# Ten idle TensorE matmuls before the first scores of the first attention

## The chip, the cores and the metric

The kernel runs on the eight cores of one Trainium2 chip. Each core works alone: no core waits for another. The metric is the device time in microseconds of the slowest core, from one launch. "Before" is the kernel without the change.

## The reference

The input x is 4 x 1024 x 256 (batch, sequence, width), float32. Four layers follow one another, each as `x = x + layernorm(layer(layernorm(x)))`:

```
L0 attention: q, k, v = x @ Wq, x @ Wk, x @ Wv   (16 heads of 16)
              p = softmax(q . k / 4) over the keys
              x + (p . v) @ Wout
L0 ffn:       10 gates, top 2 of the softmax, 8 experts of 256 x 256 with bias, weighted sum
L1 attention: 16 heads for q, one shared head of 16 for k and v
L1 ffn:       FFT over the width, a sparse complex 256 x 256 product, inverse FFT, plus bias
```

The change lies at the start of the L0 attention.

## The kernel before, in words

A core has one batch entry of 1024 tokens with its own 512 rows first; two cores share a batch entry. In the first attention it computes all 1024 queries. The work is cut into eight halves `r`: four groups of four heads, times two chunks of 512 queries. A half takes eight steps `s`, one for each 128 keys.

A float32 value is held as a high and a low part (float32r), and the products of both parts are stacked along the contraction axis of one matmul: 48 rows for a head, and 50 with the two rows that bring the maximum. `q_stack` and `k_stack` hold these stacks. Most of them are made by storing pieces to DRAM (`q_rows`, `k_rows`) and loading them back in another layout.

The softmax needs the maximum of each query over all keys before its exponentials. So each half goes through the kernel twice. In the first pass (`unit_half`, L890) TensorE makes plain scores, VectorE takes the maximum with a minus sign (`minus_max`, L828), transposes it, and GpSimd splits it into a high and a low part (L816, L818). These go to DRAM (`store_max`, L789) and come back as two more rows of `q_stack` (`load_max`, L799, four loads). In the second pass (`scores`, L936) the matmul subtracts the maximum by these rows, ScalarE takes the exponential (L868), and TensorE multiplies with the values (`weigh`, L912). Both passes run beside each other: while half `r` is in its second pass, the first pass of half `r + 1` is done in its steps 0 to 4 and the start of half `r + 2` in steps 5 to 7.

Periods -2 and -1 have first passes only, filled with the projections (`piece`, `direct`, `values`, all of them matmuls at L578). After the last `values` product TensorE comes to `scores(0, 0, 0)`, which waits for the loads of the first maxima (`max_loaded`).

Every engine works through its own instructions in the order in which they are written. SP issues nearly all DMAs, in one queue. Around the change its order is: store and load the maxima of half 0; store the last k piece (L287); load the k stack (L310) and the q stack (L300) of half 2; store the last two q pieces (L287, six DMAs); then, in period 0, store and load the maxima of half 1, load the k stack of group 3 and the q stacks of the halves 3 to 7.

`self.raw` counts ScalarE's copies of the projected pieces out of PSUM (L537); the pieces use the banks 4 and 5 in turn (`RING_BANK` is 4). The scores also start in bank 4 (`ST_BANK`). Two older places already run matmuls whose results nobody reads: six at the very start (`keep_warm`, L571) and 14 ahead of the second attention (L1886).

Of the kernel before, what the change touches and what calls it, by code (L numbers as in the profile page):

```python
# [27 lines left out]
B, S, D, H = 4, 1024, 256, 16  # L28
# [30 lines left out]
def ge(engine, semaphore, value):  # L59

    if value > 0:
        engine.wait_ge(semaphore, value)
# [254 lines left out]
class FirstProjection:  # L317
# [6 lines left out]
    PIECES = (("k", 0, 0), ("k", 0, 1), ("q", 0, 0), ("k", 1, 0), ("q", 1, 0), ("k", 1, 1), ("q", 0, 1), ("q", 1, 1))  # L324
    FIRST_DIRECT = 3
    WARM, WARM_BANK = 6, 7
    DVE_TILES = 2
    VALUES = ((0, 0), (1, 0), (0, 1), (1, 1))
    WEIGHT = {"k": 0, "q": 1, "v": 2}
# [138 lines left out]
    def normal_tiles(self, dve, c):  # L468
        m = self.m
        dve.wait_ge(self.rstd_ready, c + 1)  # L470
        for t in range(self.DVE_TILES):
            i = CHUNK * c + t
# [17 lines left out]
    def scalar(self, act):  # L490
        m, sig, io = self.m, self.sig, self.io
        act.dma_start(m.ident[:, :], io["ident"]).then_inc(sig.ident_loaded, 16)
        act.wait_ge(self.rstd_ready, 1)
        for t in range(self.DVE_TILES, CHUNK):
            self.normal_tile(act, 0, t)
        self.weight_rows_high(act, 0)
        self.split_x(act, 0)
        act.wait_ge(self.rstd_ready, 2)
        for t in range(self.DVE_TILES, CHUNK):
            self.normal_tile(act, 1, t)  # L500
# [49 lines left out]
    def tensor(self, pe):  # L550
        m, sig = self.m, self.sig
        pe.wait_ge(sig.constants_set, 1)
        for _ in range(self.WARM):
            self.keep_warm(pe)
        pe.wait_ge(sig.ident_loaded, 16)
        for c in range(CHUNKS):
            for t in range(CHUNK):
                if t < self.DVE_TILES:
                    pe.wait_ge(self.xln_dve, self.DVE_TILES * c + t + 1)
                else:  # L560
                    pe.wait_ge(self.xln_act, (CHUNK - self.DVE_TILES) * c + t + 1 - self.DVE_TILES)
                for k in range(KC):
                    ins = pe.transpose(m.psum[:, self.XT_BANK + KC * c + k, t * P:(t + 1) * P],
                                       m.xln0[c][:, t, k * P:(k + 1) * P], m.ident[:, :])
            ins.then_inc(self.xt_full, 1)
        for n in range(self.FIRST_DIRECT):
            self.direct(pe, n)

    def keep_warm(self, pe):
        m = self.m  # L570
        pe.matmul(m.psum[:, self.WARM_BANK, :], m.warm[:, 0:P], m.warm, start=True, stop=True)  # L571

    @staticmethod
    def products(pe, dst, left, right):
# [101 lines left out]
class Attention:  # L676
# [203 lines left out]
    def tensor(self, pe):  # L880
        m = self.m

        def unit_half(r, unit, index, slot, half, kh):
            side, pair, t = unit // self.SIDE, unit // QT % HPS, unit % QT
            if kh == 0:
                ge(pe, self.item_done, index - 1)
            if kh == 0 and side == 0:
                self.before.wait_loaded(pe, half, pair, t)
            rows = slice(side * ROW_TILE, side * ROW_TILE + ROWS)
            ins = pe.matmul(m.psum[:, self.S_BANK + 2 * slot + kh, :],  # L890
                            self.queries(rows, half, pair, slice(t * P, (t + 1) * P)),
                            self.keys(rows, half, pair, slice(kh * 512, (kh + 1) * 512)), start=True, stop=True)
            if kh == 1:
                ins.then_inc(self.item_full, 1)

        def out_item(r):
            if r < self.halves - 1:
                pe.wait_ge(self.exp_done, r * KT * HG + self.OUT_PLACE - self.ST_BANKS + 1)
            pe.wait_ge(self.zt_ready, r)
            if r == self.halves:  # L900
                self.hooks.wait_out_bank(pe)
            for t in range(QT):
                ins = pe.transpose(m.psum[:, self.out_bank(r), t * P:(t + 1) * P],  # L903
                                   self.zt[(r - 1) % 2][:, t * P:(t + 1) * P], m.ident[:, :])
            ins.then_inc(self.out_full, 1)

        def weigh(r, s):
            pe.wait_ge(self.exp_done, r * KT * HG + HG * (s + 1))
            if s == 0:
                ge(pe, self.zt_ready, r)  # L910
            for h in range(HG):
                ins = pe.matmul(m.psum[h * VW:(h + 1) * VW, self.PV_BANK, :], self.values(r, s, h),  # L912
                                self.probs[s % self.P_SLOTS][:, h, :], start=(s == 0), stop=(s == KT - 1),
                                tile_position=(0, h * VW))
            ins.then_inc(self.pv_done, 1)

        def scores(r, s, at):
            i, h = s * HG + at, self.BLOCK_AT[at]
            if i == 0:
                pe.wait_ge(self.max_loaded[r % 2], self.MAX_LOADS * (r // 2 + 1))  # L920
            if r == 0 and i == 0:
                self.before.wait_free(pe)
            if r == 0 and i == 2:
                self.before.wait_values(pe)
            bank, depth = self.st_bank(r, i)
            earlier = i + (i >= self.OUT_PLACE) - self.ST_BANKS
            if r == self.halves - 2 and i == self.NEXT_AT * HG:
                pe.wait_ge(self.item_done, self.starts[self.halves - 1])
            if depth > self.ST_BANKS:
                pe.wait_ge(self.exp_done, r * KT * HG + i - depth + 1)  # L930
            elif earlier == self.OUT_PLACE and r > 0:
                pe.wait_ge(self.out_done, r)
            else:
                ge(pe, self.exp_done, r * KT * HG + earlier + (earlier <= self.OUT_PLACE))
            rows = slice(h % 2 * ROW_TILE, h % 2 * ROW_TILE + ROWS + PARTS)
            pe.matmul(m.psum[:, bank, :], self.keys(rows, r, h // 2, slice(s * P, (s + 1) * P)),  # L936
                      self.queries(rows, r, h // 2, slice(0, HQ)), start=True, stop=True).then_inc(self.st_full, 1)

        for r in self.periods():
            on = 0 <= r < self.halves  # L940
            todo = self.ring(r)
            for s in range(KT):
                units = [x[1:] for x in todo if x[0] == s]
                half = r + 1 if s < self.NEXT_AT else r + 2
                for side in range(2):
                    for kh in range(2):
                        if on:
                            scores(r, s, 2 * side + kh)
                        if units:
                            unit_half(r, *units[side], half, kh)  # L950
                if s >= 1 and on:
                    weigh(r, s - 1)
                if s == 0 and 0 <= r - 1 < self.halves:
                    weigh(r - 1, KT - 1)
                if s == self.OUT_STEP and r > 0:
                    out_item(r)
                self.hooks.tensor(pe, self, r, s)
# [1155 lines left out]
```

## Time and profile before

| what | value |
|---|---|
| median of 3 runs | 479.48 us (476.78 to 480.18) |
| the profiled execution | 475.82 us |
| its span (slowest core, core 2) | 474.0 us |
| spans of the eight cores | 472.1 to 474.0 us |
| busy in core 2: TensorE matmul, VectorE, ScalarE, GpSimd | 418.7, 339.7, 262.0, 87.3 us |

The span runs from a core's first to its last instruction; the run's time is 1.8 us more. Times in the rows are microseconds from the start of the core's span. The profile has the spans of all eight cores, and rows of core 0 are used beside those of core 2.

### The profile page before, as it was taken

To read this page: it belongs to the slowest core of one execution; us is meant where nothing else is said; L and a number is where in the kernel's file an instruction comes from. 1 tells how busy PE (TensorE), PEld (TensorE's weight loads), DVE (VectorE), ACT (ScalarE), POOL (GpSimd) and SP (SyncE) were. 2 spreads that over 40 slices of the span, in tenths; PEclk is the share of its full clock that TensorE was granted. 3 is DMA by queue.
4 is the path that set the end of the run, shared out by engine and by line. 5 is a ranking of instruction groups with operands and counts; after the bars stand their busy time and mean duration, and the time that the engine had idled before them with its cause. 6 is when DMAs were issued, how large, how long until landed. Compare 5 with 4: busy or idle time off the path is not lost.

```text
span 474.0 us, 6207 instructions; the slowest of 8 cores (472.1 to 474.0 us)
## 1 busy us (share of the span) xinstructions
PE 418.7 (88%) x2248; PEld 212.5 (45%) x2248; DVE 339.7 (72%) x549; ACT 262.0 (55%) x505; POOL 87.3 (18%) x159
## 2 busy tenths in 40 slices
PE   6787949999999999999999898988999989999972
PEld 3554632333333333333436676764366433333321
DVE  4478636889888888985455876865688788995343
ACT  2533334777777778776782243136301577777850
POOL 6222210000040312310320334133000000101111
PEclk9599985999999999999999998999999999999995
DMA  6105527494010101040002000000000000000000
GB/s 179 26 25 120 120 86 145 126 160 110 15 50 1 50 3 47 6 111 6 0 1 79 0 2 0 1 1 1 1 0 5 0 6 0 6 1 6 12 24 11
DMA packets 17023, 18.28 MB, mean 39 GB/s; under 512 B 6022, under 2 KB 12704, under 8 KB 16992
## 3 DMA queue, kind: packets, MB, share of 16 engines
q1 hardware_dynamic: 16768, 17.81, 16.0%
q8 instruction: 18, 0.29, 0.3%
q14 instruction: 13, 0.11, 0.1%
q10 hardware_dynamic: 224, 0.07, 0.1%
HBM read 12.48 MB, written 5.24 MB: 37 GB/s over the span
## 4 chain that ended last, share of the span: by engine, by line
PE 62%; DVE 13%; ACT 12%; DMA 5%; issue 4%; POOL 2%; SPq 1%; ACTq 0%; POOLq 0%; DVEq 0%
PE psum L912 18%; PE psum L936 17%; ACT scratch L868 9%; DVE minus_max L828 5%; PE psum L578 4%; PE psum L890 4%; PE psum L1242 2%; PE psum L1244 2%; PE psum L1243 2%; PE psum L664 2%; PE psum L1198 2%; PE psum L903 1%; PE psum L1886 1%; DMA x_res<-in_x 1%; DMA q_stack<-q_rows 1%
## 5 line engine op out<-in xcount | busy, mean ns | idle before, releaser
L828 DVE TENSOR_REDUCE minus_max<-psum 128x1 f32<-128x1024 f32 x192 | 225.7, 1219 | 44.4 <-PE psum L890 43.8
L868 ACT ACTIVATE scratch<-psum 128x512 f32<-128x512 f32 x384 | 199.3, 606 | 73.7 <-PE psum L936 73.6
L936 PE MATMUL psum<-q_stack,k_stack 50*128 50x512 f32 x256 | 92.6, 466 | 16.9 <-ACT scratch L868 9.4
L912 PE MATMUL psum<-scratch,v_blocks 128*32 128x512 f32 x768 | 104.9, 618 | 2.6 <-ACT scratch L878 1.1
L890 PE MATMUL psum<-k_stack,q_stack 48*128 48x512 f32 x256 | 94.9, 475 | 5.3 <-DVE k_stack L107 3.8
L936 PEld LDWEIGHTS psum<-q_stack,k_stack 50*128 50x128 f32 x256 | 42.0, 193 | 87.3 <-ACT scratch L868 61.8
L936 PE MATMUL psum<-k_stack 50*128 50x512 f32 x128 | 42.9, 452 | 4.5 <-ACT scratch L868 3.3
L890 PEld LDWEIGHTS psum<-k_stack,q_stack 48*128 48x128 f32 x256 | 41.1, 193 | 11.4 <-issue 4.7
L890 PE MATMUL psum<-k_stack 48*128 48x512 f32 x128 | 43.1, 453 | 1.6 <-DVE k_stack L1685 1.1
L816 POOL TENSOR_TENSOR max_parts<-turned,zeros 128x32 fp32r<-128x32 f32 x12 | 3.0, 253 | 191.5 <-DVE turned L833 191.5
L1519 DVE SCALAR_TENSOR_TENSOR scratch<-psum,nb_t,scratch 128x256 f32<-128x256 f32 x64 | 27.0, 477 | 11.5 <-PE psum L1244 4.9
L936 PEld LDWEIGHTS psum<-k_stack 50*128 50x128 f32 x128 | 19.0, 184 | 35.6 <-ACT scratch L868 28.3
L912 PEld LDWEIGHTS psum<-scratch,v_blocks 128*32 128x32 f32 x768 | 15.5, 108 | 29.7 <-ACT scratch L868 19.2
L1242 PE MATMUL psum<-staging,q_stack 128*128 128x512 f32 x64 | 26.7, 418 | 0.0
L1244 PE MATMUL psum<-staging,q_stack 128*128 128x512 f32 x64 | 25.5, 399 | 0.0
L1243 PE MATMUL psum<-staging,q_stack 128*128 128x512 f32 x64 | 25.4, 398 | 0.0
L890 PEld LDWEIGHTS psum<-k_stack 48*128 48x128 f32 x128 | 18.5, 184 | 9.4 <-DVE minus_max L828 5.4
L99 ACT ACTIVATE expert_raw<-psum,row_signs_sb 112x512 fp32r<-112x512 f32 x14 | 9.5, 685 | 16.3 <-PE psum L578 8.7
L107 DVE SCALAR_TENSOR_TENSOR k_stack<-psum,row_signs_sb,expert_raw 112x512 fp32r<-112x512 f32 x12 | 8.9, 748 | 10.3 <-ACT expert_raw L99 10.2
L1835 POOL TENSOR_TENSOR spec_var<-spec_mv,eps_col 128x1 f32<-128x1 f32 x12 | 2.3, 192 | 70.5 <-DVE spec_mv L1915 70.5
L1615 PE MATMUL psum<-scratch 128*112 128x512 f32 x32 | 15.1, 603 | 0.2 <-DVE k_stack L107 0.2
L487 POOL TENSOR_TENSOR staging<-scratch,staging 128x512 fp32r<-128x512 f32 x8 | 10.3, 1288 | 25.8 <-ACT scratch L537 25.8
(183 smaller groups left out, 448.0 us busy)
## 6 DMA issues: line engine op xcount, KB each, us to landing
q_stack<-q_rows SPq DMA_DIRECT2D x14, 192.0 KB, 8.6
k_stack<-k_rows SPq DMA_DIRECT2D x18, 128.0 KB, 4.8
q_rows<-staging SPq DMA_DIRECT2D x9, 256.0 KB
expert_raw<-in_expert_w SPq DMA_DIRECT2D x8, 256.0 KB, 3.1
x_res<-in_x SPq DMA_DIRECT2D x4, 256.0 KB, 5.4
k_rows<-staging SPq DMA_DIRECT2D x4, 256.0 KB
scratch<-in_wq SPq DMA_DIRECT2D x1, 896.0 KB, 5.8
k_rows<-staging SPq DMA_DIRECT2D x4, 128.0 KB
```

Of the source, the lines that this page charges most:

```text
L487: pool.tensor_tensor(dst[:, LOW, b, :], self.m.piece_raw[n % 2], dst[:, HIGH, b, :].bitcast(F32), ALU.subtract).then_inc(self.low, 1)
L578: ins = pe.matmul(dst, left(a, k), right(b, k), start=(k == 0 and i == 0), stop=(k == KC - 1 and i == 2))
L828: dve.tensor_reduce(m.minus_max[:, par, unit:unit + 1], m.psum[:, bank:bank + 2, :], AX.XY, ALU.max, negate=True).then_inc(self.item_done, 1)
L868: act.activation(self.probs[s % self.P_SLOTS][:, h, :], m.psum[:, self.st_bank(r, i)[0], :], ACT.Exp, scale=SCALE).then_inc(self.exp_done, 1)
L890: ins = pe.matmul(m.psum[:, self.S_BANK + 2 * slot + kh, :], self.queries(rows, half, pair, slice(t * P, (t + 1) * P)), self.keys(rows, ha ...
L912: ins = pe.matmul(m.psum[h * VW:(h + 1) * VW, self.PV_BANK, :], self.values(r, s, h), self.probs[s % self.P_SLOTS][:, h, :], start=(s == 0 ...
L936: pe.matmul(m.psum[:, bank, :], self.keys(rows, r, h // 2, slice(s * P, (s + 1) * P)), self.queries(rows, r, h // 2, slice(0, HQ)), start= ...
L1242: pe.matmul(dst, self.x_high[par][:, k, t, :], high, start=(k == 0), stop=False)
L1243: pe.matmul(dst, self.x_high[par][:, k, t, :], low, start=False, stop=False)
L1244: ins = pe.matmul(dst, self.x_low[par][:, k, t, :], high, start=False, stop=(k == KC - 1))
L1519: dve.scalar_tensor_tensor(out=self.y[par][:, t, :], in0=m.psum[:, self.E_BANK + 2 * (s % 2) + t, half * D:(half + 1) * D], scalar=self.we ...
L1615: ins = pe.matmul(self.m.psum[StackRows.ROWS, self.Q_BANK + n % 2, :], self.m.wq1[:, k, HPS * i + pair, :], self.m.xt1[0][:, k, :], start= ...
```

## The change

Before TensorE waits for the first maxima, it waits for the last raw copy of a piece (so that nobody reads bank 4 any more), and then runs ten matmuls of the identity with 256 columns of x. They write the first 256 columns of bank 4. Nobody reads the result, and the first scores overwrite the bank.

```diff
+    WARM_MAXIMA = 10
...
+    def keep_clock(self, pe):
+        m = self.m
+        pe.wait_ge(self.raw, len(self.PIECES))
+        for _ in range(self.WARM_MAXIMA):
+            pe.matmul(m.psum[:, self.RING_BANK, 0:D], m.ident[:, :], m.x[:, 0, :], start=True, stop=True)
...
         def scores(r, s, at):
             i, h = s * HG + at, self.BLOCK_AT[at]
+            if r == 0 and i == 0 and self.layer == 0:
+                self.before.keep_clock(pe)
             if i == 0:
                 pe.wait_ge(self.max_loaded[r % 2], self.MAX_LOADS * (r // 2 + 1))
```

## Rows read from the trace of the kernel before

**Rows 1.** The page of core 2: busy us by engine, and the granted clock in slices.

```profile
PE 418.7 (88%) x2248; PEld 212.5 (45%) x2248; DVE 339.7 (72%) x549; ACT 262.0 (55%) x505; POOL 87.3 (18%) x159
...
PEclk9599985999999999999999998999999999999995
```

**Rows 2.** The chain that ended last, core 2: start us, us, what.

```profile
60.85 2.49 DMA max_parts<-max_parts
```

**Rows 3.** Timeline of core 2: start us, us, engine, line [idle before <- releaser].

```profile
58.26 0.59 ACT L537 COPY scratch<-psum 128x512 f32<-128x512 f32 x1
...
59.77 1.70 PE L578 MATMUL psum<-w_parts,q_stack 128*128 128x256 f32 x12
...
67.43 0.79 PE L936 MATMUL psum<-q_stack,k_stack 50*128 50x512 f32 x1 [5.96 <-DMA q_stack<-max_parts]
```

**Rows 4.** Windows of core 2: busy by engine, granted clock, DMA share, GB/s.

```profile
64.00:68.00 4.00, 0.57 (x2) 0.50 (x4) 0.00 (x0) 0.00 (x0) 0.00 (x0) 0.80 0.12 15
...
76.00:80.00 4.00, 3.74 (x16) 1.01 (x16) 2.29 (x3) 2.01 (x5) 0.00 (x0) 0.50 1.00 138
80.00:84.00 4.00, 4.00 (x18) 1.16 (x16) 2.10 (x3) 1.62 (x4) 0.00 (x0) 0.57 0.56 196
84.00:88.00 4.00, 3.62 (x27) 1.35 (x26) 3.95 (x5) 3.40 (x8) 0.51 (x2) 1.00 0.52 202
```

**Rows 5.** Timeline of TensorE on core 2: four of the value products.

```profile
76.34 1.93 PE L912 MATMUL psum<-scratch,v_blocks 128*32 128x512 f32 x8
...
80.84 1.93 PE L912 MATMUL psum<-scratch,v_blocks 128*32 128x512 f32 x8
...
87.33 1.06 PE L912 MATMUL psum<-scratch,v_blocks 128*32 128x512 f32 x8
...
90.00 1.06 PE L912 MATMUL psum<-scratch,v_blocks 128*32 128x512 f32 x8
```

**Rows 6.** Timeline of TensorE on core 2, ahead of the second attention.

```profile
368.33 3.29 PE L1886 MATMUL psum<-x_res,ident 128*128 128x256 f32 x14
371.55 0.49 PE L936 MATMUL psum<-k_stack 50*128 50x512 f32 x1
```

**Rows 7.** Window of core 2 over those matmuls, columns as in rows 4.

```profile
368.00:372.00 4.00, 4.00 (x22) 2.98 (x20) 2.36 (x2) 0.00 (x0) 0.00 (x0) 1.00 0.00 0
```

**Rows 8.** Timeline of SP's DMA issues on core 2.

```profile
75.23 4.15 SPq L287 DMA_DIRECT2D q_rows<-staging  x6
87.14 0.35 SPq L789 DMA_DIRECT2D max_parts<-max_parts  x1
88.89 2.73 SPq L799 DMA_DIRECT2D q_stack<-max_parts  x4
...
109.22 0.34 SPq L789 DMA_DIRECT2D max_parts<-max_parts  x1
```

**Rows 9.** Timeline of TensorE's weight loads on core 2, first of half 1.

```profile
93.66 0.18 PEld L936 LDWEIGHTS psum<-q_stack,k_stack 50*128 50x128 f32 x1 [0.84 <-DMA q_stack<-max_parts]
```

**Rows 10.** Windows of core 0, columns as in rows 4.

```profile
76.00:80.00 4.00, 3.55 (x28) 1.18 (x26) 3.77 (x4) 3.18 (x7) 0.00 (x0) 0.95 1.04 139
...
94.00:96.00 2.00, 2.00 (x12) 0.69 (x12) 1.44 (x2) 1.84 (x4) 0.00 (x0) 0.50 1.03 141
...
98.00:102.00 4.00, 3.38 (x24) 1.21 (x26) 3.54 (x4) 3.75 (x8) 0.00 (x0) 1.00 1.04 165
```

**Rows 11.** Timeline of SP's DMA issues on core 0.

```profile
84.52 0.35 SPq L789 DMA_DIRECT2D max_parts<-max_parts  x1
89.34 2.73 SPq L799 DMA_DIRECT2D q_stack<-max_parts  x4
110.06 0.34 SPq L789 DMA_DIRECT2D max_parts<-max_parts  x1
```

**Rows 12.** Timeline of TensorE on core 0: the first scores of halves 0 and 1.

```profile
67.80 0.79 PE L936 MATMUL psum<-q_stack,k_stack 50*128 50x512 f32 x1 [6.10 <-DMA q_stack<-max_parts]
...
93.35 0.71 PE L936 MATMUL psum<-q_stack,k_stack 50*128 50x512 f32 x1 [2.17 <-DMA q_stack<-max_parts]
```

## The prediction

> **What bounds the kernel now.** I read the page first. TensorE is busy 88% of the span and VectorE 72%, and the strip of TensorE's clock has two dips: near its start and around 66 to 84 us [rows 1]. The change lies at the second dip, so everything below is read from that stage.
>
> The chain of waits says what starts it. The first attention needs the maxima of its first half, and they go through DRAM: the store takes from 60.85 us to 60.85 + 2.49 = 63.34 us, SP then issues the loads [rows 2]. TensorE has nothing to do in that time. Its last value product ends at 59.77 + 1.70 = 61.47 us and its first score starts at 67.43 us: 5.96 us of idle, ended by that load [rows 3]. I call 67.43 us T0 of core 2, and T1 the first score of the next half (one half is eight steps of keys).
>
> The windows show the price. The granted clock is 0.80 on average in 64 to 68 us, 0.50 in 76 to 80 us, 0.57 in 80 to 84 us and 1.00 from 84 us on [rows 4]. So TensorE falls to its 1.2 GHz level just before T0 and is back at 2.4 GHz at about 83.5 us (in the last cold window 0.57 = 0.5 + 0.5 x 0.14, which is 0.56 us of 4). The pitch of one step, read between two starts of L912, is 80.84 - 76.34 = 4.50 us cold and 90.00 - 87.33 = 2.67 us warm [rows 5]. Cold, TensorE is the bound; warm, VectorE, ScalarE and TensorE share a loop of 2.67 us.
>
> **The change, part by part.**
>
> *The wait on the raw pieces.* It guards bank 4, which the idle matmuls write. ScalarE's last raw copy (L537) ends at 58.26 + 0.59 = 58.85 us, 2.6 us before TensorE gets there [rows 3]. Cost nothing; cover: those 5.96 us.
>
> *The ten matmuls.* The trace has the same form: identity against 256 columns of x, at L1886, where 14 records (two for each matmul) take 3.29 us [rows 6]. That is 3.29 / 14 = 0.235 us a record, 20 records, 4.70 us. They run from 61.47 to 66.17 us on core 2, and end 1.26 us before T0. So they delay nothing. If the clock were low they would take twice as long, 9.4 us, and would push T0 back by 61.47 + 9.4 - 67.43 = 3.4 us; but the clock is at 1.00 when they begin, and around L1886 it stays at 1.00 [rows 4, 7]. They read SBUF and write a bank nobody reads; no transfer depends on them. In the attention that follows L1886 at 371.55 us the scores start warm [rows 6]. I take it that these do too, with 1.26 us idle.
>
> *What a warm start is worth in TensorE's own work.* The store of the next maxima, issued once a fixed part of the half is done, tells the progress. On core 2 it is issued at T0 + (87.14 - 67.43) = T0 + 19.71 us cold, while in the warm half that follows it is issued 109.22 - 93.66 = 15.56 us after T1 [rows 8, 9]. So the warm start brings that store forward by 4.15 us, 0.9% of the run, if all that follows moves too.
>
> *Where that goes.* It does not all move, and core 0 shows why. Core 0 came back to full clock at about 76.4 us, 7 us sooner than core 2 (0.95 in 76 to 80 us against 0.50) [rows 4, 10]. It issued the store at 84.52 us, which is T0 + 16.72 us with its T0 at 67.80 us; but the loads behind it were not issued until 89.34 us [rows 11, 12]. The store took 4.8 us, from issue to landing, where core 2's took 88.89 - 87.14 = 1.75 us [rows 8, 11]. Counted from T0 the landings agree: 89.34 - 67.80 = 21.54 us on core 0 and 88.89 - 67.43 = 21.46 us on core 2, though one store went out 3 us earlier. What ends then is the other traffic of the same queue: the six q_rows stores, issued from 75.23 to 79.38 us, and what lies ahead of them [rows 8], while the DMA engines still move 202 GB/s in 84 to 88 us [rows 4]. None of it waits for TensorE's attention work, so it keeps its time. T1 on core 0 is 93.35 us, T0 + 25.55 us, after an idle of 2.17 us ended by the maxima; T1 on core 2 is 93.66 us, T0 + 26.23 us [rows 9, 12]. The gain of the changed kernel at T1 is therefore 26.23 - 25.55 = 0.7 us, not 4.15 us.
>
> The Trainium skill, page "DMA: Bandwidth & Descriptors", section "Queues, rings and completion order", says that on each DMA engine descriptors are consumed in ring order; by that rule an earlier store still waits for the bulk ahead of it, as the two landings show, and without it the sum would be the full 4.15 us.
>
> *What the new wait costs.* Core 0 was idle for 2.17 us before T1 although it was behind by 16.72 - 15.56 = 1.16 us; with a warm start the idle is 2.17 + 1.16 = 3.3 us. After core 0's idle its clock was 0.50 in 94 to 96 us [rows 10], and its next store was issued at 110.06 us, 16.71 us after T1 where core 2, warm, needed 15.56 us [rows 8, 9, 11]: 1.15 us lost to a dip that is over by the next windows, 1.00 from 98 us on [rows 10]. So core 0's way through both halves, T0 to the second store, is 110.06 - 67.80 = 42.26 us, and core 2's, with its far longer cold stretch, is 109.22 - 67.43 = 41.79 us. Core 0 had lost 0.47 us.
>
> In the changed kernel all eight cores take core 0's way, with a longer idle before T1. The dip costs at least core 0's 1.15 us; at the other end, were it as long as the one after T0, 4.15 us. The bounds of the change are so -0.7 us (no dip) to -0.7 + 4.15 = +3.5 us. The run ends with the slowest of eight cores, and the dips after T0 differ by 7 us between two of them, so I take somewhat more than core 0's: 1.9 us. Sum: -0.7 + 1.9 = +1.2 us. The profiled execution took 475.82 us for a span of 474.0 us, which makes 477.0 us; the median of three runs is 479.48 us, so 480.7 us.
>
> The Trainium skill, page "TensorE: Matmul & The Clock Gate", section "Loop structure matters more than you think", says that a long wait for a transfer between matmuls lets the engine go cold; the trace agrees, with 0.50 after core 0's 2.17 us. By that rule the change only moves the cold stretch from T0 to T1.
>
> **Rivals.**
> - *The gain comes through whole.* The store of the maxima lands 1.8 us after its issue, as on core 2, and T1 moves by 4.15 us: 475.3 us. For it: it is a small transfer. Against it: core 0's 4.8 us. Chance 0.10.
> - *Bound by the store, but no dip.* The idle before T1 is split so that the clock stays: 0.7 us gained, 478.8 us. For it: 1 to 2 us of idle does not always lower the clock (I assume it for the 1.26 us before T0). Against it: 2.17 us did. Chance 0.17.
> - *The dip at T1 is long.* Slower: the clock falls in the 3.3 us before T1, and the half behind it runs cold as long as the one behind T0 did, 16 us on core 2. Price 4.15 - 0.7 = 3.5 us, 483.0 us. It decides from about 10 us cold on one core, because the slowest core sets the time. For it: both are starts of a half after an idle. Against it: at T1 TensorE has L912 work at once, and core 0 was back by 98 us. Chance 0.13.
> - *The matmuls do not hold the clock.* The remaining 1.26 us and two thin first steps without L912 let it fall anyway, and all stays as it was: 479.5 us. Against it: the warm start at 371.55 us. Chance 0.15.
>
> **How the numbers follow.** The forecast, +0.5 to +2.3 us (480.0 to 481.8 us), has 0.45. The likeliest is 480.7 us. The range goes from the whole gain, 475.3 us, to just above the long dip, 483.5 us; the runs of before themselves spread from 476.78 to 480.18 us. About 1% is what a measurement of this kernel can tell from no change, and that is 4.8 us. No mechanism above reaches it: the largest gain is 4.15 us and the long dip costs 3.5 us. What is left for both signs is the spread of the runs: faster by over 1% 0.05, within 1% 0.88, slower 0.07.
>
> **What would show it.** In the trace after: twenty records of the new line ending about 1.3 us before the first L936; clock 1.00 from 60 to 85 us; the store of maxima issued at about T0 + 15.6 us but its loads not before T0 + 21.4 us; an idle of 3 to 4 us before T1, ended by q_stack<-max_parts; a stretch at 0.50 behind it. I would be wrong if the loads of the maxima are issued before T0 + 20 us, if the bulk traffic ends earlier than before, or if the clock behind T1 stays at 1.00.

## The result, and the profile after

The changed kernel is slower by half a percent: the ratio to before is 1.0049, 95% interval 1.0032 to 1.0065. Its median is 480.45 us in 21 runs; the median of before over as many runs is 478.68 us. The forecast was 480.7 us. The profiled execution took 480.59 us with spans from 473.1 to 478.8 us, where before had 472.1 to 474.0 us: three cores stayed within 0.5 us of themselves, three took 1.9 to 3.5 us longer, two (4 and 6) 5.6 and 5.2 us, and the slowest core sets the time. The medians are over all runs; some runs of any kernel here are some per cent longer, with one die at a lowered clock, and every ratio compares the others alone.

The page of the slowest core, core 6. The clock strip is the one to set beside [rows 1]:

```profile
PE 424.5 (89%) x2268; PEld 215.3 (45%) x2268; DVE 339.7 (71%) x549; ACT 261.6 (55%) x505; POOL 86.7 (18%) x159
...
PEclk9798998879999999999998998999999999999995
```

There are twenty matmul records more, and the deep dip behind 66 us became two shallower ones. The timeline of TensorE on core 6 (start us, us, instruction, idle before it and who ended it) answers to [rows 3, 6, 12]; in the new file L936 has become L945 and L912 has become L919:

```profile
59.60 1.70 PE L585 MATMUL psum<-w_parts,q_stack 128*128 128x256 f32 x12
61.15 4.48 PE L578 MATMUL psum<-x_res,ident 128*128 128x256 f32 x20
66.75 0.50 PE L945 MATMUL psum<-q_stack,k_stack 50*128 50x512 f32 x1 [1.12 <-DMA q_stack<-max_parts]
...
87.90 1.07 PE L919 MATMUL psum<-scratch,v_blocks 128*32 128x512 f32 x8
92.10 0.79 PE L945 MATMUL psum<-q_stack,k_stack 50*128 50x512 f32 x1 [3.13 <-DMA q_stack<-max_parts]
```

The idle matmuls take 4.48 us and end 1.12 us before T0. The second row with a DMA behind it is T1: TensorE has run out of work and waits 3.13 us for the maxima of half 1. That wait is new. SP's DMA issues on core 6, beside [rows 8, 11]:

```profile
74.29 4.18 SPq L287 DMA_DIRECT2D q_rows<-staging  x6
82.33 0.35 SPq L796 DMA_DIRECT2D max_parts<-max_parts  x1
87.99 2.73 SPq L806 DMA_DIRECT2D q_stack<-max_parts  x4
...
110.72 0.34 SPq L796 DMA_DIRECT2D max_parts<-max_parts  x1
```

The store of the next maxima goes out at 82.33 - 66.75 = T0 + 15.58 us (before: T0 + 19.7 us), and the loads behind it at 87.99 - 66.75 = T0 + 21.24 us (before: T0 + 21.46 us). Four microseconds of head start have become 0.2 us. The windows of core 6 (granted clock is the third number from the end), beside [rows 4]:

```profile
64.00:68.00 4.00, 2.67 (x16) 1.65 (x14) 0.45 (x1) 0.72 (x2) 0.00 (x0) 1.00 0.20 34
68.00:72.00 4.00, 3.94 (x18) 1.22 (x18) 4.00 (x4) 3.30 (x7) 0.00 (x0) 0.86 0.37 121
72.00:76.00 4.00, 4.00 (x24) 1.58 (x20) 2.52 (x3) 2.12 (x5) 0.00 (x0) 0.71 1.02 154
76.00:80.00 4.00, 3.27 (x26) 1.29 (x28) 3.35 (x3) 3.28 (x7) 0.00 (x0) 1.00 0.94 157
...
88.00:92.00 4.00, 0.97 (x8) 0.06 (x8) 1.39 (x2) 0.89 (x2) 0.00 (x0) 0.92 0.07 10
92.00:96.00 4.00, 3.90 (x16) 1.32 (x16) 2.36 (x2) 2.08 (x4) 0.00 (x0) 0.50 1.08 160
96.00:100.00 4.00, 4.00 (x20) 1.31 (x16) 2.36 (x2) 2.56 (x5) 0.00 (x0) 0.50 1.00 145
100.00:104.00 4.00, 3.99 (x26) 1.69 (x22) 2.36 (x2) 2.06 (x4) 0.00 (x0) 0.80 1.09 192
```

The clock is 1.00 up to T0, falls for 3.4 us at about T0 + 4 us, and falls again at the end of the wait, to stay at its 1.2 GHz level until about 102 us. Over all eight cores, times in microseconds from each core's own T0 ("dip" is a stretch at the 1.2 GHz level; "store" is the store of the maxima of half 1, "loads" the loads behind it, "second store" the store of the maxima of half 2):

| core | T0 us | idle before T0 | dip behind T0: start, length | store | loads | T1 | idle before T1 | dip at T1 | second store | span |
|---|---|---|---|---|---|---|---|---|---|---|
| 0 | 67.17 | 1.23 | 2.2, 13.7 | 19.3 | 21.5 | 26.2 | 0.4 | none | 41.8 | 473.9 |
| 3 | 66.18 | 1.88 | 2.6, 13.7 | 19.4 | 21.4 | 26.2 | 0.4 | none | 41.8 | 473.1 |
| 7 | 67.72 | 1.86 | 2.7, 13.7 | 19.4 | 20.9 | 26.2 | 0.4 | none | 41.7 | 474.7 |
| 1 | 67.05 | 0.88 | 4.1, 3.4 | 15.6 | 21.5 | 25.7 | 3.5 | 6.8 | 43.0 | 475.5 |
| 2 | 65.86 | 1.15 | 3.8, 3.4 | 15.6 | 21.6 | 25.6 | 3.4 | 6.8 | 42.9 | 473.9 |
| 5 | 67.10 | 1.08 | 4.0, 3.4 | 15.6 | 21.7 | 25.9 | 3.7 | 6.8 | 43.2 | 475.6 |
| 6 | 66.75 | 1.12 | 4.1, 3.4 | 15.6 | 21.2 | 25.4 | 3.1 | 10.2 | 44.0 | 478.8 |
| 4 | 66.30 | 0.88 | 4.4, 10.2 | 18.3 | 21.7 | 26.0 | 1.1 | 10.2 | 45.2 | 478.5 |

Before, six cores had their second store at T0 + 41.8 us, core 0 at 42.3 us and core 4 at 42.8 us. So the table is ordered as the forecast says, with one group that it did not have: on cores 0, 3 and 7 the idle matmuls did not keep the clock, half 0 ran cold as before, and nothing changed. On the others half 0 got faster, the wait for the maxima absorbed it, and the dip at T1 cost more than was won.

A second loss comes later, on all eight cores, and has nothing to do with T1. From the store of the maxima of half 4 to that of half 7 every core of before needed 66.2 us; the cores of the changed kernel needed 67.6 to 68.2 us. The stores of the halves 4 and 5 took 2.6 to 3.5 us there from issue to landing, against 1.4 to 1.5 us before, and no other data was moving. The DMA rows of core 6 (packets, MB, share of the engines) show it, first the 1.2 us from the issue of the store of half 4, then the 2 us after them:

```profile
q1 hardware_dynamic: 135, 0.03, 12.1%
q8 instruction: 1, 0.02, 6.6%
```

```profile
q1 hardware_dynamic: 9, 0.00, 1.2%
```

The same store in core 6 of before, 1.6 us from its issue:

```profile
q1 hardware_dynamic: 144, 0.03, 9.8%
```

The store has 144 packets, 128 with data and 16 of 4 bytes that close it. In the changed kernel 135 of them start in the first 1.2 us and nine, one sixteenth, only later. What stands between is one packet of a queue that the profile calls "instruction", from 155.88 to 157.14 us. All sixteen late stores of the changed kernel look like this: fifteen of the sixteen closing packets have started 1.2 us after the issue, and the sixteenth starts 0.24 to 0.26 us after that one packet has ended. In the nine traces in which SP issues these stores (before, the changed kernel, experiments 1 to 7), 98 of the 432 stores for the halves 2 to 7 took over 2 us, and in 97 of them an instruction packet began between 0.1 us before and 1.5 us after the issue. Which halves it meets goes with the number of matmuls that were added, and is the same on all eight cores:

| idle matmuls added | kernels | halves, of 2 to 7, whose store it lengthens |
|---|---|---|
| 0 | before, experiment 3 | none |
| 10 or 12 | the changed kernel, experiments 5 and 6 | 4 and 5 |
| 15 | experiments 1 and 4 | 3 and 4 |
| 17 | experiment 7 | 2 and 3 |
| 20 | experiment 2 | 2 |

The pattern says that this side effect of the change lies in the number of its instructions and not in what they do; how they move the packet no run shows. Behind it the cores part again: up to the first store of the second attention five cores got 1.1 to 1.6 us back, and cores 4 and 6 lost another 1.0 and 1.3 us, as short dips between 245 and 296 us came and went.

### The profile page after: what moved, and what is told of

It is laid out like the page before. It is cut to its first block, busy times and chain, and to the rows that moved or that the text cites. A ratio compares the mean times of both kernels' runs of the same rounds, so it can differ in the third digit from the quotient of the medians.

```text
span 478.8 us, 6247 instructions; the slowest of 8 cores (473.1 to 478.8 us)
## 1 busy us (share of the span) xinstructions
PE 424.5 (89%) x2268; PEld 215.3 (45%) x2268; DVE 339.7 (71%) x549; ACT 261.6 (55%) x505; POOL 86.7 (18%) x159
## 4 chain that ended last, share of the span: by engine, by line
PE 59%; DVE 16%; ACT 9%; DMA 6%; issue 4%; POOL 2%; SPq 2%; ACTq 0%; POOLq 0%; DVEq 0%
PE psum L919 15%; PE psum L945 14%; DVE minus_max L835 8%; ACT scratch L875 7%; PE psum L585 5%; PE psum L897 5%; DMA max_parts<-max_parts 3%; PE psum L1251 2%; PE psum L1252 2%; PE psum L1253 2%; PE psum L671 2%; DMA q_stack<-max_parts 2%; SPq L806 2%; PE psum L1207 2%; DMA x_res<-in_x 1%
## 5 line engine op out<-in xcount | busy, mean ns | idle before, releaser
L919 PE MATMUL psum<-scratch,v_blocks 128*32 128x512 f32 x768 | 105.5, 622 | 2.6 <-ACT scratch L885 1.1
L945 PE MATMUL psum<-q_stack,k_stack 50*128 50x512 f32 x256 | 92.6, 464 | 16.9 <-ACT scratch L875 9.4
L945 PEld LDWEIGHTS psum<-q_stack,k_stack 50*128 50x128 f32 x256 | 41.6, 191 | 88.0 <-ACT scratch L875 65.9
L945 PE MATMUL psum<-k_stack 50*128 50x512 f32 x128 | 42.9, 452 | 4.5 <-ACT scratch L875 3.3
L945 PEld LDWEIGHTS psum<-k_stack 50*128 50x128 f32 x128 | 19.0, 184 | 35.5 <-ACT scratch L875 28.4
L919 PEld LDWEIGHTS psum<-scratch,v_blocks 128*32 128x32 f32 x768 | 15.5, 108 | 29.3 <-ACT scratch L875 18.3
L1252 PE MATMUL psum<-staging,q_stack 128*128 128x512 f32 x64 | 25.7, 401 | 0.0
```

The lines of the kernel that those rows point to most:

```text
L1252: pe.matmul(dst, self.x_high[par][:, k, t, :], low, start=False, stop=False)
```

## The experiments

In all of them "T0", "T1" and the stores are as above. The theory is that T1 is bound by the landing of the store of the maxima, which bulk traffic holds back until T0 + 21 to 22 us, and that the wait this opens lowers the clock.

**1. Half 0 warm on every core.** Twelve idle matmuls, and three more in the first two steps of half 0:

```diff
-    WARM_MAXIMA = 10
+    WARM_MAXIMA = 12
...
+                    if self.layer == 0 and r == 0 and (s, side) in ((0, 1), (1, 0), (1, 1)):
+                        pe.matmul(m.psum[:, self.PV_BANK, 0:D], m.ident[:, :], m.x[:, 0, :], start=True, stop=True)
```

> Twelve idle matmuls before the first scores, and three more in the first two steps of half 0, so that half 0 is warm on every core. Store-bound theory: the store of the next maxima goes out at T0 + 15.6 us on every core, its loads not before T0 + 21.2 us, T1 at T0 + 25.5 us after an idle of over 3 us, and a dip of the clock behind T1 on every core; second store at T0 + 43 us or later; 1 to 3 us slower than before (ratio 1.003 to 1.007). Rival, the dips behind T0 are what slows the changed kernel: without them ratio 1.000 or below. Rival, the idle matmuls themselves are paid: no dip behind T1, and T1 later than T0 + 26 us.

Measured: ratio 1.0049 (1.0021 to 1.0076), the same loss as the changed kernel. Five cores had no dip behind T0 (three still had one). On those five the store went out at T0 + 15.35 us, the loads at T0 + 20.9 to 21.7 us, T1 came at T0 + 25.1 to 25.8 us after 3.1 to 3.8 us of idle, all five had a dip at T1 (6.8 us on four, 10.2 us on one), and their second stores were at T0 + 42.4 to 43.7 us. Core 3, with T0 at 67.71 us: SP's issues, then TensorE's T1, then the windows of the dip.

```profile
83.05 0.35 SPq L796 DMA_DIRECT2D max_parts<-max_parts  x1
89.14 2.73 SPq L806 DMA_DIRECT2D q_stack<-max_parts  x4
110.55 0.34 SPq L796 DMA_DIRECT2D max_parts<-max_parts  x1
```

```profile
93.25 0.79 PE L945 MATMUL psum<-q_stack,k_stack 50*128 50x512 f32 x1 [3.56 <-DMA q_stack<-max_parts]
```

```profile
68.00:72.00 4.00, 3.78 (x21) 1.68 (x19) 3.49 (x3) 3.39 (x7) 0.00 (x0) 1.00 0.37 121
...
92.00:96.00 4.00, 2.75 (x12) 1.32 (x16) 1.46 (x2) 1.86 (x4) 0.00 (x0) 0.54 0.80 129
96.00:100.00 4.00, 4.00 (x24) 1.30 (x16) 2.23 (x3) 1.95 (x5) 0.00 (x0) 0.60 0.99 133
```

With half 0 at full clock the kernel is still slower than before, and its slowest core (6, 477.1 us) is one of those five. Cores 4 and 7, which were cold for 6.8 us behind T0, did better than the warm ones: an idle of 0.8 to 0.9 us at T1, no dip there, second stores at T0 + 41.2 to 41.5 us, and the shortest spans of all (471.6 and 471.4 us). So the rival that blames the dips behind T0 falls. Part of the loss is the late stores of the halves 3 and 4: from the second store to the store of half 7 the warm cores needed 0.5 to 1.0 us more than before.

**2. The same, and the clock held at T1 too.** Five idle matmuls between the last exponential of half 0 and the wait for the maxima of half 1:

```diff
+            if r == 1 and i == 0 and self.layer == 0:
+                pe.wait_ge(self.exp_done, r * KT * HG)
+                for _ in range(5):
+                    pe.matmul(m.psum[:, self.ST_BANK, 0:D], m.ident[:, :], m.x[:, 0, :], start=True, stop=True)
```

> As e1, and five idle matmuls (2.4 us) also in the wait before T1. Store-bound theory: T1 stays at T0 + 25.5 us, the clock behind it stays at 1.00, second store at T0 + 41.1 us, so 0.7 us faster than before (ratio 0.998) and 2 us or more faster than e1. Rival, the idle matmuls themselves are paid: slower than e1 by up to 2.4 us.

Measured: ratio 1.0008 (0.998 to 1.0037). No core had a dip at T1. The four cores without a dip behind T0 had the same T1 as in experiment 1 (T0 + 25.1 to 25.7 us) and the second store at T0 + 40.6 to 41.2 us: 1.1 us or more sooner than on any core of experiment 1 with a dip at T1. TensorE on core 0, with the idle matmuls in the wait, then the window behind T1:

```profile
88.29 2.42 PE L931 MATMUL psum<-x_res,ident 128*128 128x256 f32 x10
91.87 0.49 PE L949 MATMUL psum<-q_stack,k_stack 50*128 50x512 f32 x1 [1.15 <-DMA q_stack<-max_parts]
```

```profile
92.00:96.00 4.00, 3.53 (x24) 1.55 (x24) 3.03 (x3) 2.95 (x6) 0.00 (x0) 1.00 1.04 155
```

The price of the dip is what separates these two: (42.4 to 43.7) - (40.6 to 41.2), 1.2 to 3.1 us. And ten records more made the kernel faster, so in a wait of that length the idle matmuls are not what costs. The expected 0.998 was not reached, for two reasons seen here. The other four cores, cold for 6.8 us behind T0, had little or no idle at T1, paid for the five matmuls and had the second store at T0 + 42.9 us (T0 + 41.2 to 41.5 us on the cores 4 and 7 of experiment 1, as cold and without them). And the second store itself landed late: on core 0 the loads follow 110.71 - 107.43 = 3.3 us behind it where core 0 of before needed 1.48 us. It is so on all eight cores, 2.9 to 3.5 us, and on each an instruction packet stands in that store.

```profile
107.43 0.34 SPq L796 DMA_DIRECT2D max_parts<-max_parts  x1
110.71 2.72 SPq L806 DMA_DIRECT2D q_stack<-max_parts  x4
```

**3. The kernel before, with the bulk traffic out of the way.** The six q_rows stores move behind the loads of half 3, and the q loads of halves 4 to 7 move to the two periods after:

```diff
             stacks.load_q(sp, m, 2)
-            for n in range(6, len(self.PIECES)):
-                self.store_piece(sp, n)
         if r == 0:
             stacks.load_k(sp, m, 3)
             stacks.load_q(sp, m, 3)
+            for n in range(6, len(self.PIECES)):
+                self.store_piece(sp, n)
             sp.wait_ge(self.v_full, len(self.VALUES))
-            for half in range(GROUPS, 2 * GROUPS):
+        if r in (1, 2):
+            for half in range(GROUPS + 2 * (r - 1), GROUPS + 2 * r):
                 stacks.load_q(sp, m, half)
```

> The kernel before, with the six q_rows stores moved behind the loads of half 3, and the q loads of halves 4 to 7 spread over the two periods after. No idle matmuls. Store-bound theory: the cold half 0 issues its store at T0 + 19.8 us as before, loads at about T0 + 21.3 us, T1 at T0 + 26.2 us, no change (ratio 0.998 to 1.002). Rival, the bulk traffic slows the kernel before by itself: T1 earlier and ratio 0.998 or below.

Measured: ratio 0.998 (0.9958 to 1.0002), which alone does not tell the two apart. The cores do. Six had a dip of 17.1 or 20.5 us at T0, issued the store at T0 + 19.6 to 19.9 us and the second no earlier than T0 + 41.8 us: no change, as a cold half sets the pace. Core 1 had a dip of only 10.2 us, like core 0 of [rows 11, 12]:

```profile
83.61 0.34 SPq L790 DMA_DIRECT2D max_parts<-max_parts  x1
85.11 2.76 SPq L800 DMA_DIRECT2D q_stack<-max_parts  x4
105.78 0.34 SPq L790 DMA_DIRECT2D max_parts<-max_parts  x1
```

Its T0 is 66.87 us, so the store is at T0 + 16.74 us, the same as core 0 of before (16.72 us), but the loads follow after 1.5 us, not 4.8 us, and the second store is at T0 + 38.9 us instead of 42.3 us. With the bulk moved, the 3 us that core 0 had won and lost again are kept. Core 7, with a dip of 13.7 us, had its second store at T0 + 39.7 us. The q loads of the halves 4 to 7 go along with the six stores in this edit and were not moved alone; at T1 they can't matter, since SP issues them behind the loads of the maxima of half 1 in both orders.

**4. Experiment 1 with that move.** The diffs of 1 and 3 together.

> e1 with the stores moved as in e3. Store-bound theory: store of the maxima at T0 + 15.6 us, loads at about T0 + 17.3 us, no idle at T1, T1 at about T0 + 22.2 us, no dip behind it, second store at about T0 + 37.8 us: 4 us faster than before (ratio 0.991). Rival, another transfer takes its place (the q loads of half 2, or the bulk at the second store): an idle stays and the gain is under 1.5 us (ratio 0.997 or above).

Measured: ratio 0.9936 (0.991 to 0.9961), the fastest kernel of this study: 0.64% faster than before, and 1.1% faster than experiment 1, from which it differs only by the place of DMAs. All cores had the loads 1.5 us behind the store, and seven had T1 at T0 + 21.9 to 22.1 us with no idle, and the second store at T0 + 37.5 to 37.7 us, as expected. Core 2, with T0 at 67.30 us:

```profile
82.64 0.34 SPq L797 DMA_DIRECT2D max_parts<-max_parts  x1
84.12 3.40 SPq L807 DMA_DIRECT2D q_stack<-max_parts  x4
104.83 0.35 SPq L797 DMA_DIRECT2D max_parts<-max_parts  x1
```

The missing 0.2% to 0.991: core 1, idle for 1.30 us before T0, still dipped for 6.8 us and ended last (473.7 us), and cores 2 and 6 dipped once more near 137 us, behind late maxima of half 3 (126.82 to 130.27 us on core 2). These did not meet the q and expert loads: in that stretch the profile has 144 packets of the store's queue and one instruction packet. The stores of the halves 3 and 4 met it on all eight cores.

**5. The changed kernel with only the move.**

> The changed kernel with only the six q_rows stores moved (and the q loads of halves 4 to 7 spread). Store-bound theory: on every core the loads of the next maxima follow the store by 1.5 us, no idle and no dip at T1; cores with a short dip behind T0 have T1 at T0 + 22 to 23 us, cores with the long one (13.7 us) at about T0 + 26 us; so the slowest core decides, 2 to 3 us faster than the changed kernel (ratio to before 0.997 to 1.001). Rival, the idle matmuls themselves cost: no faster than the changed kernel (ratio 1.003 or above).

Measured: ratio 0.9994 (0.9975 to 1.0013), 0.55% below the changed kernel. So most of the loss of the changed kernel goes when the maxima are not held back. The move alone, without idle matmuls, is experiment 3 (0.998): beside it these ten gained nothing either, and the two intervals overlap. On all eight cores the loads followed 1.5 us behind the store and no core dipped at T1; T1 was at T0 + 21.6 to 24.9 us where it is known. The slowest core, 4, has instead a dip of 13.7 us from 180.0 us on that no other core has. It starts right behind a wait for the maxima of half 5, whose store met the instruction packet and took 3.1 us:

```profile
179.89 0.74 PE L946 MATMUL psum<-q_stack,k_stack 50*128 50x512 f32 x1 [1.26 <-DMA q_stack<-max_parts]
```

The other cores waited 0.3 to 1.0 us there and had no dip.

**6. Twelve idle matmuls alone.** One execution, no ratio.

> The changed kernel with twelve idle matmuls and none in the first steps. If what is left idle before T0 lowers the clock behind T0, then cores with under 0.9 us idle have no dip behind T0, as in e1. If the thin first steps do, then all cores still dip at T0 + 4 to 5 us.

Measured: 481.43 us. Six of eight cores had no dip behind T0, so neither clean alternative holds: core 4 dipped although its idle matmuls ended no earlier than the load, core 1 after 1.44 us of idle. All six warm cores then waited at T1, for 4.1 to 5.8 us, and dipped there, five of them for 10.2 us with second stores at T0 + 44.3 to 45.6 us. Core 7:

```profile
93.97 0.79 PE L945 MATMUL psum<-q_stack,k_stack 50*128 50x512 f32 x1 [5.63 <-DMA q_stack<-max_parts]
```

Without the three matmuls of experiment 1 in its first steps a warm half 0 has its store out at T0 + 14.4 us, a microsecond earlier, and the wait grows by it: the better the first wait is covered, the longer the second. On four of these cores the store also landed later than on any other warm core, at T0 + 22.7 to 23.2 us. An instruction packet ended 1.1 to 1.3 us before those landings, the distance of the late stores of the changed kernel (1.1 us).

**7. Experiment 4 with fourteen idle matmuls and one q load in each of four periods.**

> e4 with fourteen idle matmuls, and one q load of halves 4 to 7 in each of four periods. Store-bound theory: no core dips behind T0, T0 up to 0.6 us later, second store at T0 + 37.6 us on all cores, maxima of the later halves no longer late: fastest of all, ratio 0.990 to 0.993. Rival: T0 moves by more than it gains, ratio above e4's 0.994.

Measured: ratio 0.9948 (0.9924 to 0.9972), not to be told from experiment 4. No core dipped behind T0, and all second stores were at T0 + 37.5 us, as expected. But the loads behind the second store came 2.7 to 3.4 us after it, against 1.5 us in experiment 4, and four cores dipped at T0 + 47 us. Core 1 at the start of half 2:

```profile
112.26 0.50 PE L945 MATMUL psum<-q_stack,k_stack 50*128 50x512 f32 x1 [1.29 <-DMA q_stack<-max_parts]
```

The six moved stores do not hold them. The DMA rows of core 1 from 104.4 to 107.7 us, while the second store (issued at 104.45 us) was under way:

```profile
q1 hardware_dynamic: 144, 0.03, 5.1%
q8 instruction: 1, 0.02, 2.5%
```

With two matmuls more than experiment 4, the instruction packet meets the stores of the halves 2 and 3 in place of 3 and 4.

**8. The store of the maxima from GpSimd.** Experiment 1, with this store taken out of SP's queue:

```diff
+                if self.layer == 0:
+                    pool.wait_ge(self.max_split, r + 2)
+                    pool.dma_start(self.max_dram[par], self.max_parts[:, par, :, :].bitcast(F32)).then_inc(
+                        self.max_stored, 16)
```

> e1 with the store of the maxima of the first attention issued by GpSimd, right behind its split, instead of SP. If the maxima are held back by what is queued ahead of them in SP's own queue, the store lands well before T0 + 21 us; the four loads, still in SP's queue, are issued then but land no earlier than the bulk ends (about T0 + 21.5 us), so T1 at T0 + 22 to 24 us instead of T0 + 25.5 us, a shorter idle, and a time 1 to 3 us under e1's (ratio to before 0.996 to 1.002). If it is the engines' load as a whole, whatever the queue, the loads are still issued at T0 + 21.2 us or later and the ratio stays at e1's 1.005.

Measured: ratio 1.0086 (1.0052 to 1.012). On core 5, T0 at 64.89 us, GpSimd's issue and SP's loads:

```profile
80.52 0.56 POOL L830 DMA_DIRECT2D max_parts<-max_parts  x1 [0.30 <-POOL max_parts L827]
```

```profile
85.16 3.38 SPq L808 DMA_DIRECT2D q_stack<-max_parts  x4
```

The store took 85.16 - 80.52 = 4.6 us in a queue of its own, and landed at T0 + 20.3 us, about one microsecond before those of experiment 1. So the place in SP's queue is at most a small part of what holds it; the traffic itself is the larger one. The Trainium skill, page "DMA: Bandwidth & Descriptors", section "Queues, rings and completion order", says that each DMA engine takes turns between the queues that have work, packet by packet; by that the small store should have passed the bulk. This trace shows it for half of the store alone: of its sixteen closing packets eight start by 82.3 us and eight at 84.5 to 84.6 us. That the kernel became slower than experiment 1 comes later: even its undisturbed stores take 1.73 to 1.78 us, against 1.44 to 1.51 us from SP, those of the halves 2 to 4 take 2.3 to 3.9 us, and three cores dip once more at T0 + 50 us.

**9. Experiment 4 with the store from GpSimd.**

> e4 with the store of the maxima issued by GpSimd as in e8. The later halves, whose maxima e4 had late by 1 to 2 us behind q and expert loads, get them sooner: same T1 (T0 + 22 us), no dips at halves 2 and 3, ratio 0.990 to 0.993. Rival, a GpSimd store takes longer from issue to landing than SP's 1.5 us and the later maxima come later in every half: ratio 0.995 or above.

Measured: ratio 0.9988 (0.9961 to 1.0015), 0.5% behind experiment 4: the ratio is where the rival put it, and the length of a GpSimd store, 1.73 to 1.78 us in experiment 8, bears it out.

## Why the prediction was right, and where not

- *Ten matmuls in the wait, 4.70 us, T0 unmoved.* Right: 4.48 us, ended 0.9 to 1.9 us before T0, and T0 of 65.9 to 67.7 us is where it was.
- *"I take it that these do too", a warm start of half 0.* Wrong on every core. The clock fell behind T0 on all eight, for 3.4 us on four, 10.2 us on one and 13.7 us on three. On those three the rival "the matmuls do not hold the clock" is what happened. The analogue at 371.55 us [rows 6] had no idle between the matmuls and the scores; here 0.9 to 1.9 us were left. The forecast survived this because half 0 had time to spare: the store bound absorbed short dips, and the long ones only restored the old pace.
- *A store brought forward by 4.15 us.* The number is right, T0 + 15.6 us on four cores against 15.56 us, but by luck. The 15.56 us were read from half 1 of before and taken for half 0, and half 0 is shorter: three cores of experiment 5 that had ten idle matmuls and no dip issued the store at T0 + 14.4 us. The dip of 3.4 us that was not expected gave the 1.2 us back.
- *T1 held by the store's landing at T0 + 21.5 us, gain 0.7 us.* Right: 20.9 to 21.7 us on all eight cores, T1 at T0 + 25.4 to 25.9 us on the four. Experiments 3, 4 and 5 show the cause by taking the traffic away: the store then lands 1.5 us after its issue. The part of it that named the queue's order was not borne out: experiment 8.
- *An idle of 3.3 us, and a dip behind it.* Right: 3.1 to 3.7 us and a dip on each of the four, and experiment 2 removes the dip alone.
- *Dip cost 1.9 us, net +1.2 us.* Right as far as it goes: against T0 + 41.8 us, second stores moved by +1.1 to +1.4 us on the three cores with 6.8 us of dip and by +2.2 us on core 6 with 10.2 us; core 4, cold twice, was 2.4 us later than in before. But three cores did not move here at all, and the sum has no term for what came later: +1.4 to +2.0 us on every core from the late stores of the halves 4 and 5, which come with the added instructions. The slowest cores ended 4.5 and 4.8 us behind the slowest of before. Core 6 lost 5.2 us against its own span of before: 2.2 us up to the second store, 1.9 us from the late stores and 1.3 us behind them, less 0.2 us by which its T0 was sooner. The ratio means +2.3 us, twice the sum; the absolute time came close because the three runs of before that the forecast started from had a median 0.8 us above that of 21 runs.
- *The rivals.* "The gain comes through whole" is experiment 4, not this kernel; "no dip" is experiment 2.

## What to carry to other kernels

A stall that is filled or shortened only pays as far as the next resource is late, and a trace of the unchanged kernel can hold the answer: one core that happened to be fast in this stage showed both the bound of T1 and the price of the wait behind it. Before warming a stage, look whether its successor's small, latency-bound transfer shares its time with bulk traffic that could go later; here moving six stores (and, with them, four q loads) was what made the warm-up worth anything: experiments 1 and 4 differ in that alone, +0.49% and -0.64%, and the move without a warm-up gave -0.2%. Added instructions are not free even where they fill a wait: look whether the stores and loads behind them still land as fast as before. And where a pause cannot be removed, cover it to its end, and cover the next one too.

## What was not expected of the hardware

- How much idle was left before T0 went with whether TensorE's clock fell behind it. In experiments 1, 2, 4 and 7, where the first two steps also carried three idle matmuls, eight cores had 0.89 us or more left and a dip behind T0 (0.89 to 2.56 us), and the other 24 had 0.90 us or less and none. Without those three matmuls cores dipped with as little as 0.63 us left (experiment 5, core 2). Once down, the clock stayed down for 3.4 to 20.5 us although TensorE was busy.
- A store of 32 KB took 1.5 us from issue to landing without bulk traffic, 4.8 to 6.3 us with it (up to 8.8 us in experiment 6), and 4.5 to 4.8 us from another engine's queue, while the DMA engines showed a mean busy share of only 0.48 to 0.54 (core 0 of before, core 5 of experiment 8).
- One packet of the instruction queue, 16 KB in 0.9 to 1.5 us, holds back a sixteenth of such a store, and with it the landing: up to 3.5 us in place of 1.5 us. Twenty records more in TensorE's program were enough to bring it onto two stores of every core. In before it stands in the store of half 0, which took 2.5 to 2.8 us on all eight cores.
